# A graph layer with residual norm on one core: one program block, early x rows, moved leftover rows and reloads

**Profile.** How to read it: one execution, slowest core, us unless ns; L and a number is a source line. 1 busy time by engine, 2 the same in 40 slices (tenths; PEclk the granted TensorE clock), 3 DMA queues, 4 the chain that set the end, 5 groups by cost and what they waited for, 6 DMA issues and landing times. The chain is left out here.

```text
span 1050.2 us, 14752 instructions
## 1 busy us (share of the span) xinstructions
PE 940.8 (90%) x4379; PEld 711.6 (68%) x4379; DVE 640.3 (61%) x1731; ACT 590.3 (56%) x1205; POOL 365.3 (35%) x356
## 2 busy tenths in 40 slices
PE   5899999999999999999999999994077799999883
PEld 4788888888888888888888888883044344444331
DVE  3354554555455545568777776762056698888775
ACT  3345445444544455338667656761078478888666
POOL 5653445335443544002666666666300000000000
PEclk9899999999999999999999999997579999999997
DMA  6629888678646865613887877755399568888995
GB/s 189 205 75 365 302 247 287 220 255 250 214 156 197 271 196 156 230 41 91 193 194 178 215 181 197 160 102 56 54 400 423 214 175 277 265 281 261 317 309 217
DMA packets 127405, 226.22 MB, mean 215 GB/s; under 512 B 11303, under 2 KB 88841, under 8 KB 127361
## 3 DMA queue, kind: packets, MB, share of 16 engines
q1 hardware_dynamic: 98256, 161.77, 47.8%
q0 software_dynamic: 23488, 38.42, 17.0%
q10 hardware_dynamic: 5616, 25.56, 5.9%
HBM read 135.93 MB, written 89.78 MB: 215 GB/s over the span
## 5 line engine op out<-in xcount | busy, mean ns | idle before, releaser
L396 POOL DMA_INDIRECT land<-in_x,cur x196 | 189.3, 966 | 58.9 <-issue 52.1
L610 DVE TENSOR_TENSOR x_lo<-bank,x_hi 128x512 fp32r<-128x512 f32 (+1 forms) x150 | 101.8, 679 | 158.1 <-ACT x_hi L448 84.3
L431 POOL DMA_INDIRECT node_table<-sums,cur x98 | 162.1, 1654 | 102.4 <-DMA node_table<-sums,cur 60.4
L448 ACT ACTIVATE x_hi<-bank 128x512 fp32r<-128x512 f32 (+1 forms) x150 | 88.1, 588 | 152.4 <-PE bank L810 152.4
L826 PE MATMUL bank<-x_hi,w1m_hi 128*128 128x512 f32 (+1 forms) x300 | 124.6, 415 | 0.0
L826 PE MATMUL bank<-x_hi,w1h_hi 128*128 128x512 f32 (+1 forms) x300 | 122.2, 407 | 0.7 <-DVE x_lo L610 0.7
L826 PE MATMUL bank<-x_hi,w1m_lo 128*128 128x512 f32 (+1 forms) x300 | 117.2, 391 | 0.0
L826 PE MATMUL bank<-x_lo,w1m_hi 128*128 128x512 f32 (+1 forms) x300 | 116.8, 389 | 0.0
L826 PE MATMUL bank<-x_hi,w1h_lo 128*128 128x512 f32 (+1 forms) x300 | 116.2, 387 | 0.0
L826 PE MATMUL bank<-x_lo,w1h_hi 128*128 128x512 f32 (+1 forms) x300 | 115.8, 386 | 0.0
L1203 PE MATMUL bank<-xr,ident 128*128 128x512 f32 (+1 forms) x234 | 94.1, 538 | 2.3 <-DMA xr<-in_x 2.3
(11 more groups left out here) (154 smaller groups left out, 1954.0 us busy)
## 6 DMA issues: line engine op xcount, KB each, us to landing
res<-node_table SPq DMA_DIRECT2D x48, 640.0 KB, 7.5
node_table<-zero SPq DMA_DIRECT2D x25, 1024.0 KB, 11.5
xr<-in_x SPq DMA_DIRECT2D x39, 640.0 KB, 5.1
out_rows<-ob ACTq DMA_DIRECT2D x39, 640.0 KB, 6.1
x_turned<-x SPq DMA_DIRECT2D x22, 768.0 KB, 5.0
x<-x_turned SPq DMA_DIRECT2D x22, 768.0 KB, 4.4
land<-in_edge_attr SPq DMA_DIRECT2D x24, 512.0 KB, 4.5
drow<-in_dst SPq DMA_DIRECT2D x48, 256.0 KB, 4.6
```

The source lines that it names most:

```text
L396: pool.indirect_dma_start(out=land[0:r, slot, kind, t, :], out_offset=None, in_=x, in_offset=bass.IndirectOffsetOnAxis(ap=cur[0:r, slot, k ...
L431: pool.indirect_dma_start(out=table, out_offset=bass.IndirectOffsetOnAxis(ap=cur2[0:r, g % 2, t:t + 1], axis=0), in_=sums[0:r, g % 2, t, : ...
L448: act.activation(x_hl[0][:, k, 0:n], bank[:, TURN + k % 2, 0:n], ACT.Copy).then_inc(hi_ready, 1)
L610: dve.tensor_tensor(x_hl[1][:, k, 0:n], bank[:, TURN + k % 2, 0:n], x_hl[0][:, k, 0:n].bitcast(F32), ALU.subtract).then_inc(lo_ready, 1)
```

**Old kernel.**

- median of 3 runs (lowest, highest): 1049.99 us (1049.06, 1054.73)
- the profiled execution: its time, its span: 1051.91 us, 1050.2 us
- busy share of the span: TensorE, VectorE, ScalarE, GpSimd: 90%, 61%, 56%, 35%
- mean DMA rate over the span: 215 GB/s
- edge groups (first block): from 0 to about 750 us
- table read for the sums: issued from 758.17 us
- first pass over the chunks' squares ends, coefficients begin: about 825 us
- chunk pipeline, and the end: about 833 to 1050 us
- `res<-node_table`, `xr<-in_x`, `out_rows<-ob`: median from issue to landing: 7.5, 5.1, 6.1 us
- a normalizing pass of ScalarE (L1361, 256 columns): mean 586 ns

**Computes.**

```python
feat = concat([x[dst], x[src], edge_attr], axis=1)
h = silu(feat @ w_full1.T + b_full1) @ w_full2.T + b_full2
score = sigmoid(bn(h, gamma_int, beta_int))        # bn: mean and variance over all edges
m = silu(feat @ w_n1.T + b_n1) @ w_n2.T + b_n2
out = segment_sum(score * m, dst, num_segments=N)
y = x + relu(x + bn(out, gamma_bn, beta_bn))       # bn: mean and variance over all nodes
return (y - mean(y, -1)) / sqrt(var(y, -1) + 1e-5)
```

**Patch.** All five engines' programs of the two blocks are put into one block, each engine running its edge part and then its node part; the new waits for `added` (all scatters landed) stand before the table is first read. SyncE issues the loads of the first three x chunks, of the leftover x rows and of the two broadcast rows during the edge groups 22 to 24; the SBUF tensors are declared in another order, so that these targets lie where edge data is no longer used. The mean of the table and its square are computed before the sums of squares. The work on the 40 leftover rows is cut into three parts, done in chunks 2, 3 and 4. The second load of table chunk c + 1 is issued at chunk c ahead of its x load. At the end VectorE normalizes chunk 37 whole, and ScalarE takes the root of chunk 38 ahead of the store of chunk 37.

```diff
+                if g == G - 2:
+                    sp.wait_ge(x_used, KC * (G + NP))
+                    early(sp)
...
-        with nc.Block() as block:
-            @block.sync
-            def _(sp):
-                edges_sp(sp)
... (the same for the other four engines; each edges_* is now called at the head of the node block's function)
+            ADDED = 64 * G + 16 * len(TAIL)
+            def early_sp(sp):
+                for c in range(R):
+                    sp.dma_start(xr[:, c, :], chunk(x_v, c)).then_inc(x_in[c], 16)
+                sp.dma_start(tail_x[0:NTAIL, :], x[NMAIN:N, :]).then_inc(tail_in, 16)
+                for to, v in ((gamma_row, gamma_bn), (beta_row, beta_bn)):
+                    sp.dma_start(to[:, :], v.rearrange("(o f) -> o f", o=1).to_broadcast([P, F])).then_inc(rows_in, 16)
...
             def sums_sp(sp):
+                sp.wait_ge(added, ADDED)
                 in_order(sp, body, [(0, STREAM)], RT)
                 sp.dma_start(tail_t[0:NTAIL, :], table[NMAIN:N, :]).then_inc(tail_in, 16)
-                sp.dma_start(tail_x[0:NTAIL, :], x[NMAIN:N, :]).then_inc(tail_in, 16)
-                for to, v in ((gamma_row, gamma_bn), (beta_row, beta_bn)):
-                    sp.dma_start(to[:, :], v.rearrange("(o f) -> o f", o=1).to_broadcast([P, F])).then_inc(rows_in, 16)
                 in_order(sp, body, [(STREAM, RES)], RT)
...
             def sums_dve(dve, scaled):
+                dve.wait_ge(added, ADDED)
...
+                dve.wait_ge(mean_ready, 1)
+                dve.tensor_scalar(n_mean[:, :], bank[:, CS, 0:F], 1.0 / N, None, ALU.mult).then_inc(n_step, 1)
+                dve.wait_ge(n_step, 1)
+                dve.tensor_tensor(n_var[:, :], n_mean[:, :], n_mean[:, :], ALU.mult).then_inc(n_step, 1)
... (the same two operations are taken out behind the sums)
             @block.sync
             def _(sp):
+                edges_sp(sp, early_sp)
                 sums_sp(sp)
+                def again(c):
+                    sp.wait_ge(normed, c - RT + 1)
+                    sp.wait_ge(normed_dve, c - RT + 1)
+                    sp.dma_start(res[:, RES - RT + c % RT, :], chunk(table_v, c)).then_inc(t_again[c % RT], 16)
                 def body(c, slot, turn):
+                    if isinstance(c, int) and RES <= c + 1 < C:
+                        again(c + 1)
                     if not is_first(c, R):
                         sp.wait_ge(y_ready, c - R + 1)
                         pass_waits(sp, "sp")
-                    sp.dma_start(xr[:, slot % R, :], chunk(x_v, c)).then_inc(x_in[slot % R], 16)
-                    if not in_res(c):
-                        sp.wait_ge(normed, c - RT + 1)
-                        sp.wait_ge(normed_dve, c - RT + 1)
-                        pass_waits(sp, "sp")
-                        sp.dma_start(kept(c, slot), chunk(table_v, c)).then_inc(t_again[slot], 16)
+                        sp.dma_start(xr[:, slot % R, :], chunk(x_v, c)).then_inc(x_in[slot % R], 16)
...
             def _(dve):   # body(c)
+                    if isinstance(c, int) and c == 2:
+                        tail_sum()
+                    if isinstance(c, int) and c == 3:
+                        tail_moments()
+                    if isinstance(c, int) and c == 4:
+                        tail_norm()
... (the twelve operations of these three stood ahead of chunks_in_order)
                 chunks_in_order(dve, body)
-                finish(C - 2)
-                for step in variance_steps(C - 1, (C - 1) % RT):
-                    step()
-                finish(C - 1)
+                last = C - 1
+                invert(last - 1, (last - 1) % RT)
+                shift_of(last - 1, (last - 1) % RT)
+                mean_of, mean_squared, variance, guarded = variance_steps(last, last % RT)
+                mean_of()
+                mean_squared()
+                norm(last - 1, (last - 1) % RT, (last - 1) // RT, 0)
+                variance()
+                guarded()
+                invert(last, last % RT)
+                shift_of(last, last % RT)
+                norm(last, last % RT, last // RT, NL)
...
             def _(act):   # body(c)
+                    if isinstance(c, int) and c == 4:
+                        act.wait_ge(tail_var, 1)
+                        v = tail_v[0:NTAIL, 3:4]
+                        act.activation(v, v, ACT.Sqrt).then_inc(tail_std, 1)
... (this root stood ahead of chunks_in_order)
                 chunks_in_order(act, body)
-                norm(C - 2, (C - 2) % RT, (C - 2) // RT)
                 put(C - 3, (C - 3) % RT)
                 root(C - 1, (C - 1) % RT)
+                put(C - 2, (C - 2) % RT)
                 norm(C - 1, (C - 1) % RT, (C - 1) // RT, NL)
-                put(C - 2, (C - 2) % RT)
                 put(C - 1, (C - 1) % RT)
```

More of the change, by code:

```diff
@@ L264, in parts_of, with edges_sp @@
             return [(P, slice(0, TG))] if len(rows) == TG else [(r, slice(t, t + 1)) for t, r in enumerate(rows)]
-        def edges_sp(sp):
+        def edges_sp(sp, early):
             sp.wait_ge(c_idx, 1)
@@ L999, in gnn_program @@
             assert RES % RT == 0
-            res = sb("res", [P, RES, W])
-            xr = sb("xr", [P, R, W])
             ob = sb("ob", [P, R, W])
[L1003 to L1007, removed]
             row_sum = sb("row_sum", [P, RT, RJ])
@@ L1013, in gnn_program @@
             row_shift = sb("row_shift", [P, RT, RJ])
+            tail_v = sb("tail_v", [P, 5])
+            tail_t = sb("tail_t", [P, F])
+            xr = sb("xr", [P, R, W])
+            tail_x = sb("tail_x", [P, F])
+            gamma_row, beta_row = sb("gamma_row", [P, F]), sb("beta_row", [P, F])
+            RD = 3
+            acc2 = sb("acc2", [P, RD * F])
+            shift_hl = sb("shift_hl", [64, 2 * F], F32R)
+            tail_o = sb("tail_o", [P, F])
+            n_scale, n_shift = sb("n_scale", [P, F]), sb("n_shift", [P, F])
+            n_mean, n_var = sb("n_mean", [P, F]), sb("n_var", [P, F])
+            unread = sb("unread", [P, W], mybir.dt.bfloat16)
+            res = sb("res", [P, RES, W])
             table_v = table[0:NMAIN, :].rearrange("(p c j) f -> p c (j f)", p=P, c=C)
@@ L1017, in gnn_program @@
             out_v = out[0:NMAIN, :].rearrange("(p c j) f -> p c (j f)", p=P, c=C)
[L1018 to L1024, removed]
             def chunk(v, c):
@@ L1053, in row @@
                 return slice(j * F, (j + 1) * F)
+            x_in = [sem(f"x_in{i}") for i in range(R)]
             t_in = [sem(f"t_in{i}") for i in range(RT)]
@@ L1114, in sums_dve @@
                 dve.wait_ge(cols_ready, 1)
-                dve.tensor_scalar(n_mean[:, :], bank[:, CS, 0:F], 1.0 / N, None, ALU.mult).then_inc(n_step, 1)
-                dve.wait_ge(n_step, 1)
-                dve.tensor_tensor(n_var[:, :], n_mean[:, :], n_mean[:, :], ALU.mult).then_inc(n_step, 1)
                 dve.wait_ge(n_step, 2)
@@ L1151, in sums_pe @@
                 last.then_inc(cols_ready, 1)
-            x_in = [sem(f"x_in{i}") for i in range(R)]
             t_again = [sem(f"t_again{i}") for i in range(RT)]
@@ L1193, in _ @@
             def _(pe):
+                edges_pe(pe)
                 sums_pe(pe)
@@ L1215, in _ @@
                 chunks_in_order(pe, body)
+            @block.gpsimd
+            def _(pool):
+                edges_pool(pool)
             @block.vector
             def _(dve):
+                edges_dve(dve)
                 def scale(c, slot, turn):
@@ L1309, in _ @@
                 tt = tail_t[0:n, :]
[L1310 to L1323, removed]
@@ L1324, in _, with tail_sum @@
-                dve.tensor_scalar(tail_o[0:n, :], tt, rstd, None, ALU.mult).then_inc(tail_ready, 1)
-                chunks_in_order(dve, body)
[L1326 to L1329, removed]
-                finish(C - 2)
-                for step in variance_steps(C - 1, (C - 1) % RT):
-                    step()
-                finish(C - 1)
+                def tail_sum():
+                    link(dve.tensor_tensor(tt, tt, n_scale[0:n, :], ALU.mult))
+                    link(dve.tensor_tensor(tt, tt, n_shift[0:n, :], ALU.add))
+                    link(dve.tensor_tensor(tt, tt, tail_x[0:n, :], ALU.add))
@@ new lines, in tail_moments @@
+                def tail_moments():
+                    link(dve.scalar_tensor_tensor(out=tt, in0=tt, scalar=0.0, in1=tail_x[0:n, :],
+                                                  op0=ALU.max, op1=ALU.add, accum_out=total))
+                    link(dve.scalar_tensor_tensor(out=tail_o[0:n, :], in0=tt, scalar=1.0, in1=tt,
+                                                  op0=ALU.mult, op1=ALU.mult, accum_out=squares))
+                    link(dve.tensor_scalar(mean, total, 1.0 / F, None, ALU.mult))
+                    link(dve.tensor_tensor(var, mean, mean, ALU.mult))
+                    link(dve.scalar_tensor_tensor(out=var, in0=squares, scalar=1.0 / F, in1=var, op0=ALU.mult, op1=ALU.subtract))
```

(26 more changed lines are left out.)

**Outcome.** Run time went down by 1.5%.

The changed kernel takes 1036.29 us (median of 4 runs, 1032.17 to 1037.89) against 1050.63 us before (4 runs, 1049.06 to 1054.73): a ratio of 0.9854, 95% interval 0.9829 to 0.988, or 14.3 us less by the medians. The profiled execution took 1037.89 us, its span is 1036.2 us.

A forecast was written before the change was run, and what follows sets the result against it. Pace set by the scatter chain and block's end, table-row reloads and the order of small work. Gains of 5, 7 to 8, 1.5, 0.9, 1 and 1, minus 1.5, sum to 15.5 us: 1034.5 us, range 1028 to 1042.

The forecast's parts named there:

- Boundary: Between the last scatter and first table load: in one block the load waits for the scatters alone; 5 us gained.
- Reloads: Eight late chunk steps: issuing each table-row reload a chunk earlier covers its latency, then throughput binds; 7 to 8 us gained.
- Leftover rows: Ahead of the second chunk: twelve operations, some 4 us, leave the path; half comes back in chunks 2 to 4; 1.5 gained.
- The mean taken ahead: Two small operations on the leftover-row scale's path are taken ahead; 0.9 us gained.
- the broadcast rows out of the table stream: Loads of the broadcast rows leave the stream of table loads; 1 us gained.
- The early x loads: At the last scatters: x loads issued early disturb them; 1.5 us lost.
- The end: Last chunk: four ScalarE passes leave its path, against VectorE passes on it; 1 us gained.

**Why the total was right and two of its steps wrong.**

The main cause of the 14.3 us, the largest single one with 5.4 to 6.3 of them, is the boundary between the two program blocks. It held the first table load 8.31 us behind the end of the last scatter's issue; with one block it is 2.05 us, 6.26 us less. The boundary taken out of the old kernel by itself brought 1050.1 to 1044.3 us, and put back into the changed kernel it brought 1036.3 to 1041.6 us, with 8.28 us in that stretch again. The rest is spread: by the traces 2 to 3 us came from the earlier reloads, 2.2 from the mean and the broadcast rows, and 1.6 from the new order at the end.

**Boundary: right in kind, a little small.** The forecast was 5 us. It took the last scatter to land 2.81 us after the end of its issue, as GpSimd's wait between groups shows; with one block the first load followed after 2.05 us.

**Reloads: wrong.** The forecast said that a second load of table rows (a reload) issued one chunk earlier covers its latency, that the DMA engines' throughput then binds at 340 GB/s and 5.8 us a chunk, and that 7 to 8 us come of it. The first part held: 18.8 us of VectorE's waits for second table loads went to none. But ten steps, from the relu of chunk 28 to that of chunk 38, went only from 60.8 to 59.4 us (on average over three traces with the late reloads and three with the early ones, from 61.2 to 57.9), and with the reloads alone put back the kernel was 3.3 us slower by the medians, 1039.6 us. Two things failed. First, 340 GB/s at a DMA share of 0.98, over 10 us of the kernel before, was read as a ceiling; with x issued ahead of the early reload the same loads and stores ran at 390 GB/s at a share of 1.01 over 40 us, and the ten steps took 50.3 us. Second, the forecast didn't ask what stands in line behind the earlier load. SyncE issued the reload of the next chunk ahead of the x load of this one, in the same queue, and x, which TensorE needs sooner, came late: TensorE waited 7.5 us for x instead of 2.3, and the longest of these waits, 3.25 us, was followed by a stretch at half clock. Exchanging the two issues alone gave 1028.6 us, 7.7 us less. That the order costs this is shown; how the DMA engines share themselves between the two loads was not measured apart. The Trainium skill (DMA: Bandwidth & Descriptors, Queues, rings and completion order) says that each engine takes the descriptors of one ring, its list of transfers from one queue, in order; the trace is in line with that: the x load that ended the longest wait was issued at 986.48 us, 0.45 us behind a table load, and TensorE started on it only at 996.88.

**Leftover rows: wrong in most traces.** The forecast was 1.5 us, since about 4 us of small VectorE work left the path ahead of the second chunk and half would come back. From the scale's first operation to chunk 28's relu, the four traces with these rows inside chunks 2 to 4 show 143.9, 145.1, 143.7 and 142.4 us, the three with them ahead 143.6, 144.2 and 143.6: the means are both 143.8. The step that failed is that the work was counted as on the path: while VectorE did these rows, TensorE worked on the first chunks' matmuls, and without them TensorE was the limit. In the changed kernel it ran from 824.2 to 832.3 us at a mean granted clock of 0.58, and its six matmuls for the second chunk's x took 4.53 us instead of 2.42. The second chunk's relu came 12.9 us after the scale's first operation, against 13.3 before, and chunks 2 to 8 took 0.7 us more than before. Two of the other three traces with the rows inside show the same (4.63 and 4.60 us). In the fourth, with the boundary put back, the six matmuls took 2.42 us, the relu came after 11.3 us, and the 142.4 us are about 1.2 less than before: nearly the forecast. So the lower clock took what the move gave; why it lasted longer in three of the four traces is open. Putting the rows back alone left the time the same within its interval, which is too wide to exclude 1.5 us.

**Smaller terms.** The mean taken ahead and the broadcast rows out of the table stream: 1.9 us forecast, 2.18 measured from the first table load to the scale; the two were not taken apart. The early x loads: 1.5 us lost by the forecast, and one group's scatters came 1.9 us later (12.0 us after the group before instead of 10.1); at this group the distance is 11.6 to 12.3 us in all five traces of kernels with these loads, and 10.1 in both without them. No run took these loads out alone, so what they cost in the whole is not shown. The end: 1 us forecast, 2.7 measured, from chunk 38's relu on. About 1.6 us of it is still there with the reloads put back (13.49 to 11.89). VectorE's passes over chunk 37 ran beside ScalarE's squares, so four ScalarE passes (2.06 us) left the path and little took their place. The other 1.1 us goes with the reloads.

So the sum, 1034.5 us forecast against 1036.3 measured, came out in part by luck: the boundary, the end and an edge phase that happened to be 1.75 us shorter in the profiled execution, where 1.5 us longer was forecast, made up for reloads and leftover rows that gave little.

**What to carry to other kernels.**

What a boundary between program blocks can cost stands in the trace between the last instruction that the next part needs and that part's first one, here 8.3 us; a wait for exactly that event can take its place, and here 2.05 us of it remained. When a load is moved earlier, look at what stands behind it in the same queue and which of the two is needed first; an issue order by need, not by size or lead, was worth more here than the prefetch itself. A DMA share near 1 in a stage with waits doesn't give the engines' rate: the same transfers, issued in another order, moved 390 GB/s over 40 us at a share of 1.01, where 10 us of the kernel before had shown 340 at 0.98.

**What was not expected of the hardware.**

A short wait of TensorE for x cost about its own length again. After 3.25 us without x in the changed kernel the granted clock was 0.50 (from 997 to 1001 us), the lower of its two levels (1.2 GHz), and six matmuls took 4.64 instead of 2.42 us and the four after them 2.71 instead of 1.88, some 3.1 us more. In all the step took 11.16 us instead of 4.84. The length of the wait alone does not decide this. A wait of 0.64 us left the clock at 1.00 (the six matmuls at 988.73 took 2.42 us); in the changed kernel with the boundary put back a wait of 1.87 us did so too, and a later one of 1.50 us was followed by six matmuls of 4.11 us, at a granted clock of 0.50 from 1012.0 to 1015.4 us:

```profile
979.01 2.42 PE L1218 MATMUL bank<-xr,ident 128*128 128x512 f32 x6 [1.87 <-DMA xr<-in_x]
...
1011.92 4.11 PE L1218 MATMUL bank<-xr,ident 128*128 128x512 f32 x6 [1.50 <-DMA xr<-in_x]
```

The Trainium skill (TensorE: Matmul & The Clock Gate, Part 1: The HAM clock gate) has the idle engine at 1.2 GHz and the busy one at 2.4; the trace agrees, with about twice the time for the same matmuls.
